# Sorting stage of a two-layer kernel in a new order: transposes four units ahead, scatters over every step, residual in a later stage

## What was changed

In `route`: the transposes of a unit are made four steps ahead instead of three and the query product three instead of two; the query's weight is multiplied in by VectorE as it reads the product (`qw`) instead of being folded into two weight matrices, and ScalarE squares the weighted query where GpSimd multiplied; GpSimd's `roots` comes first in a step, and four scatters stand in every step, in three places between its other work, instead of eight in every second step; some steps of the expert choice are merged (19 instead of 23 small operations for a group) and split over two places; the tables are made inside the last step; the residual `x` is no longer added there, ScalarE copies the sum out of PSUM instead of VectorE adding. The rings become 3 groups of `x`, 7 of `xn` and 7 units of transposes (4, 4 and 6 before); `x` and the experts' weights are loaded along the steps. In `settle`: `x` is loaded again for each unit and VectorE adds it.

```diff
-        steps = range(-4, NU + 2)
+        steps = range(-6, NU + 3)
 # GpSimd
+            def scatter(v, which):
+                q, first = (v - 1) // 2, TB * ((v - 1) % 2)
+                if 0 <= q < GN:
+                    need(g, rt_dve, ROUTE, q, ROUTE)
+                    for i in which:
+                        t, k = (first + i) // TOP, (first + i) % TOP
+                        n = q * TB + t
+                        g.indirect_dma_start(out=rows[:, :], ..., in_=xn[:, q % XN, t], in_offset=None).then_inc(sent[q % XN], 16)
+
             for v in steps:
-                u = v + 2
+                f2 = v + 2
+                if 0 <= f2 < NU:
+                    need(g, zs_dve, 1, f2, 1)
+                    need(g, zq_dve, 3, f2 - 4, 1)
+                    g.tensor_tensor(sums[...], sums[...], eps[...], ALU.add).then_inc(z_pool, 1)
+                    need(g, z_pool, 2, f2, 1)
+                    g.tensor_tensor(roots[...], sums[...], power[...], ALU.pow).then_inc(z_pool, 1)
+                scatter(v, (0, 1))
                 if 0 <= v < NU:
                     hidden_low(v, 0)
-                if 0 <= u < NU:
-                    need(g, r_act, 3, u, 2)
-                    need(g, z_dve, 4, u - 2, 1)
-                    g.tensor_tensor(z2[:, u % 2], q2[:, u % 2], in_tiles(qw2_bc[:], U), ALU.mult).then_inc(z_pool, 1)
-                    g.tensor_tensor(sums[...], sums[...], eps[...], ALU.add).then_inc(z_pool, 1)
+                scatter(v, (2,))
                 # rstd of a later group, as before
+                scatter(v, (3,))
                 if 0 <= v < NU:
                     hidden_low(v, 1)
-                q = (v - 2) // 2
-                if v % 2 == 0 and 0 <= q < GN:
-                    need(g, rt_dve, ROUTE, q, ROUTE)
-                    for t in range(TB):
-                        for k in range(TOP):
-                            g.indirect_dma_start(...).then_inc(sent[q % 4], 16)
-                if 0 <= u < NU:
-                    need(g, z_dve, 4, u, 1)
-                    need(g, z_dve, 4, u - 4, 3)
-                    need(g, z_pool, 3, u, 2)
-                    g.tensor_tensor(roots[...], sums[...], power[...], ALU.pow).then_inc(z_pool, 1)
 # ScalarE, one step: tanh 0; xt_hi of v + 4; hd_hi 0; squares of psR of v + 3; tanh 1; z2; qt_hi; hd_hi 1; acc
+                if 0 <= f3 < NU:
+                    need(a, r_dve, 2, f3, 1)
+                    need(a, zs_dve, 1, f3 - 2, 1)
+                    a.activation(z2[:, f3 % 2], qw[:, f3 % 3], ACT.Square).then_inc(r_act, 1)
-                    a.activation(qsb[:, f2 % 2], psR[:, :, 0:D], ACT.Copy).then_inc(r_act, 1)
+                u = v - 1
+                if 0 <= u < NU:
+                    need(a, b_pe, 1, u, 1)
+                    a.activation(acc[:, u % 2].rearrange("p a b -> p (a b)"), psB[:, 0], ACT.Copy).then_inc(b_act, 1)
 # VectorE, one step: product 0; xt_lo; qs, qn of v + 1; qw, score of v + 3; choose or places; product 1; ...
-                    v.tensor_tensor(acc[:, u % 2], psB[:, 0].rearrange("p (t n) -> p t n", t=U),
-                                    x[:, u // GU % 4, at:at + U], ALU.add).then_inc(b_dve, 1)
+                if 0 <= f3 < NU:
+                    need(v, r_act, 3, f3, 2)
+                    v.tensor_tensor(qw[:, f3 % 3], psR[:, :, 0:D], in_tiles(qw_bc[:], U), ALU.mult).then_inc(r_dve, 1)
+                    v.tensor_tensor(score[...], psR[:, :, D:D + NE], in_tiles(ebias_bc[:], U), ALU.add).then_inc(r_dve, 1)
 # TensorE, one step, before: hidden 0; R (v + 2); Q (v + 1); T (v + 3); counts; hidden 1; B (v - 1); counts
 # TensorE, one step, after:  hidden 0; T (v + 4); R (v + 3); hidden 1; Q (v + 1); counts; B (v - 1); counts
 # settle
-        SD = 4 + 2 + 2 + 6
+        SD = 5 + 2 + 2 + 6
                     sp.dma_start(acc[:, u % 4], part[u]).then_inc(a_in[u % 4], 16)
+                    sp.dma_start(x[:, u % 4], x_dram[u]).then_inc(a_in[u % 4], 16)
...
+                v.tensor_tensor(acc[:, u % 4], acc[:, u % 4], x[:, u % 4], ALU.add).then_inc(s_dve, 1)
+                need(v, s_dve, SD, u, 1)
```

More of the change, by code:

```diff
@@ L162, in route @@
         rstd = sb("rstd", [P, 2, 3, TB])
-        xt = [sb(f"xt_{p}", [P, 6, U, KD, P], F32R) for p in ("hi", "lo")]
-        qsb = sb("qsb", [P, 2, U, D])
-        q2 = sb("q2", [P, 2, U, D])
+        xt = [sb(f"xt_{p}", [P, XT, U, KD, P], F32R) for p in ("hi", "lo")]
+        qw = sb("qw", [P, 3, U, D])
+        junk = sb("junk", [P, 2, U, D])
         z2 = sb("z2", [P, 2, U, D])
@@ L179, in route @@
         work = sb("work", [P, 2, TB, NE])
-        one = [sb(f"one{k}", [P, 2, TB, NE]) for k in range(TOP)]
+        one = sb("one", [P, 2, TOP, TB, NE])
         mask = sb("mask", [P, 2, TB, NE], F32R)
@@ L223, in load_x @@
             def load_x(g):
-                sp.dma_start(x[:, g % 4], x_dram[g]).then_inc(x_in[g % 4], 16)
+                if g < GN:
+                    need(sp, ln_act, TB, g - XR, TB)
+                    sp.dma_start(x[:, g % XR], x_dram[g]).then_inc(x_in[g % XR], 16)
             load_x(0)
             sp.dma_start(raw_q[:], halves(io["wq_cent_t"])).then_inc(small_in[IN_Q], 16)
+            load_x(1)
+            sp.dma_start(qw_bc[:], io["q_w"].partition_broadcast(P)).then_inc(const_in, 16)
             sp.dma_start(ebias_bc[:], io["ebias"].partition_broadcast(P)).then_inc(const_in, 16)
[L229 to L232, removed]
             sp.dma_start(raw_0[:], io["w0_t"].rearrange("q p m -> p q m")).then_inc(small_in[IN_0], 16)
@@ L253, in _ @@
                 if 0 <= u < NU:
-                    need(sp, b_dve, 1, u, 1)
+                    need(sp, b_act, 1, u, 1)
                     sp.dma_start(part[u], acc[:, u % 2]).then_inc(stored[u % 2], 16)
[L256 to L265, removed]
+                if v % 2 == 0 and v >= -4:
+                    load_x((v + 4) // 2 + XR)
+                if v >= 0 and v < 16:
+                    k, q = v // 8, v % 8
+                    cols = slice(q * NE * D // 8, (q + 1) * NE * D // 8)
+                    sp.dma_start(raw[:, k, cols], io["wr_t"][k * P:(k + 1) * P, cols]).then_inc(raw_in, 16)
+                if v == NU:
+                    sp.wait_ge(tb_dve, 13)
+                    for k in range(2):
+                        sp.dma_start(kept.table[0:1, k * 2 * P:(k + 1) * 2 * P].rearrange("a (p h) -> a p h", p=P),
+                                     jobs_u[:, k]).then_inc(tb_in, 16)
+            for r in range(XN):
+                sp.wait_ge(sent[r], 16 * TOP * TB * len(range(r, GN, XN)))
             for e in range(NE):
@@ L361, in rest_of_weights @@
                     a.wait_ge(small_in[i], 16)
-                    for p in range(FH // 2):
-                        a.activation(w[0][:, p], source[:, p], ACT.Copy, scale=qw_col[:, p:p + 1]).then_inc(split_act, 1)
+                    a.activation(w[0][:], source[:], ACT.Copy).then_inc(split_act, 1)
                 a.wait_ge(small_in[IN_1], 16)
@@ L435, in chain @@
                 v.wait_ge(tern_dve, own[0])
-            v.wait_ge(const_pool, POOL_CONST)
-            for to, of in ((before[:], masks[:, 1]), (behind[:], masks[:, 2]), (every[:], masks[:, 3]),
-                           (kept.pick[:], masks[:, 0]), (rank_up[:], counts_i[:, 0:NE]),
-                           (ebase[:], counts_i[:, NE:2 * NE]), (jcol[:], counts_i[:, 2 * NE:2 * NE + 4])):
-                v.tensor_copy(to, of).then_inc(const_dve, 1)
-            v.wait_ge(const_dve, 7)
-            v.wait_ge(split_act, 1)
-            v.tensor_tensor(wq[1][:], raw_q[:], wq[0][:].bitcast(F32), ALU.subtract).then_inc(split_dve, 1)
             def rest_of_weights():
@@ L511, in choose @@
-                route_op(q, 9, v.tensor_reduce(s[:, 3], work[:, r], AX.X, ALU.max))
-                need(v, c_pe, 2, q - 2, 2)
-                route_op(q, 10, v.tensor_tensor(one[0][:, r], in_tiles(rank_up[:], TB), over_tiles(s[:, 3]), ALU.is_equal))
-                route_op(q, 11, v.scalar_tensor_tensor(out=prob[:, r], in0=one[0][:, r], scalar=-2.0, in1=prob[:, r],
-                                                       op0=ALU.mult, op1=ALU.add))
-                route_op(q, 12, v.tensor_reduce(kept.share[1][:, here], prob[:, r], AX.X, ALU.max))
@@ L517, in choose @@
-                route_op(q, 13, v.tensor_tensor(work[:, r], prob[:, r], over_tiles(kept.share[1][:, here]), ALU.is_ge))
-                route_op(q, 14, v.tensor_tensor(work[:, r], work[:, r], in_tiles(rank_up[:], TB), ALU.mult))
-                route_op(q, 15, v.tensor_reduce(s[:, 4], work[:, r], AX.X, ALU.max))
-                route_op(q, 16, v.tensor_tensor(one[1][:, r], in_tiles(rank_up[:], TB), over_tiles(s[:, 4]), ALU.is_equal))
-                route_op(q, 17, v.tensor_tensor(mask[:, r], one[0][:, r], one[1][:, r], ALU.add))
+                route_op(q, 4, v.reciprocal(kept.share[0][:, here], s[:, 1]))
@@ new lines, in choose @@
```

(173 more changed lines are left out.)

248 lines of the change are left out of this document (88 added, 160 removed).

## The program it belongs to

```python
xn = _layernorm(x)
# first layer: test-time-training attention on its initial weights (one chunk), four heads
q = l2_normalize(to_heads(rms_norm(xn @ qkv_w_q.T, q_norm_w)))
o = W1 @ (silu(W0 @ q) * (W2 @ q))
# first layer: 16 routed experts, two for each token, and two shared ones
s = softmax(xn @ centroids.T + expert_biases); vals, idx = top_k(s, 2)
routed = sum_k vals[k] * (xn @ Wr[idx[k]].T + br[idx[k]])
shared = (xn @ (Ws[0] + Ws[1]).T + bs[0] + bs[1]) / 2
x = x + o + (xn + routed + shared)
# second layer: 16-head softmax attention on the RMS norm of layernorm(x),
# plus layernorm(x) @ ternary(weight).T * alpha + bias
```

## Baseline

| | before |
|---|---|
| median of 3 runs | 3546.39 us (3541.33 to 3547.56) |
| profiled execution's own time | 3545.93 us |
| its span | 3544.2 us |
| PE / PEld / DVE / ACT / POOL busy, whole span | 83% / 69% / 60% / 53% / 62% |
| PE busy and granted clock, 324 to 357 us (in `route`) | 17.20 us of 33, 0.50 |
| PE busy and granted clock, 390 to 423 us (in `route`) | 24.21 us of 33, 0.74 |
| PE busy and granted clock, 870 to 960 us (in `experts`) | 80.00 us of 90, 1.00 |
| PE busy and granted clock, 1330 to 3544 us (`phase_b`) | 2182.63 us of 2214, 0.99 |

### Its profile

The page is one execution under the profiler, slowest core; times in us unless marked ns, Lnnn a source line. Parts: engine busy times, 40 slices in busy tenths (PEclk is TensorE's granted clock), DMA queues, the critical chain, the costliest instruction groups (busy, mean ns, idle before and its releaser), DMA issues.

```text
span 3544.2 us, 49805 instructions
## 1 busy us (share of the span) xinstructions
PE 2943.5 (83%) x14674; PEld 2445.8 (69%) x14674; DVE 2127.5 (60%) x3535; ACT 1862.4 (53%) x2716; POOL 2186.5 (62%) x1418
## 2 busy tenths in 40 slices
PE   4655565648853339999999999999999999999997
PEld 4555555646743326788888888888888888888886
DVE  5344444434336666666676667767676666766674
ACT  3222222213212226677777677777777767776674
POOL 3444444442028855777777777777777777777775
PEclk8565656558975559999999999999999999999998
DMA  3111111024556652222322222222222222222221
GB/s 116 48 48 45 48 48 48 31 71 152 176 157 207 195 171 45 61 69 45 73 63 55 69 55 64 72 55 58 72 55 64 69 49 68 73 50 64 69 53 47
DMA packets 257283, 272.73 MB, mean 77 GB/s; under 512 B 96402, under 2 KB 197010, under 8 KB 257171
## 3 DMA queue, kind: packets, MB, share of 16 engines
q1 hardware_dynamic: 244884, 237.78, 25.3%
q0 software_dynamic: 12288, 33.57, 3.0%
HBM read 121.29 MB, written 82.31 MB: 57 GB/s over the span
## 4 chain that ended last, share of the span: by engine, by line
PE 59%; ACT 1%; DVE 1%; DMA 1%; POOL 1%; issue 0%; SPq 0%; POOLq 0%; ACTq 0%; DVEq 0%
PE psV_b L1602 6%; PE psV_b L1607 6%; PE psS_b L1590 6%; PE psS_b L1589 6%; PE psV_b L1603 6%; PE psN_b L1575 6%; PE psY_b L1530 4%; PE psX_b L1530 4%; PE psY_b L1531 3%; PE psY_b L1532 3%; PE psX_b L1532 3%; PE psX_b L1531 3%; POOL pp_lo_b L1321 0%; PE psN_b L1659 0%; DMA xT_lo<-xT_lo_dram 0%
## 5 line engine op out<-in xcount | busy, mean ns | idle before, releaser
L1321 POOL TENSOR_TENSOR pp_lo_b<-pf_b,pp_hi_b 128x1024 fp32r<-128x1024 f32 x512 | 1227.5, 2397 | 605.0 <-ACT pp_hi_b L1363 517.4
L1466 DVE TENSOR_REDUCE negmax_b<-psN_b 128x2 fp32r<-128x1024 f32 x512 | 627.1, 1225 | 387.8 <-PE psN_b L1575 380.0
L1358 ACT ACTIVATE pf_b<-psS_b 128x1024 f32<-128x1024 f32 x512 | 526.0, 1027 | 240.1 <-PE psS_b L1590 237.0
L1589 PE MATMUL psS_b<-qA_b,kA_b 128*128 128x512 f32 x1024 | 405.8, 396 | 6.1 <-DVE qB_b L1481 4.2
L1590 PE MATMUL psS_b<-qB_b,kB_b 68*128 68x512 f32 x1024 | 406.4, 397 | 0.0
L1602 PE MATMUL psV_b<-pp_hi_b,vals_hi_b 128*128 128x512 f32 x1024 | 402.4, 393 | 1.4
L1603 PE MATMUL psV_b<-pp_hi_b,vals_lo_b 128*128 128x512 f32 x1024 | 402.3, 393 | 0.0
L1575 PE MATMUL psN_b<-kA_b,qA_b 128*128 128x512 f32 x1024 | 322.4, 396 | 5.0 <-DVE negmax_b L1466 4.9
L1607 PE MATMUL psV_b<-pp_lo_b,vals_hi_b 128*128 128x512 f32 x1024 | 318.1, 392 | 4.9 <-POOL pp_lo_b L1321 4.9
L1382 ACT ACTIVATE kA_b<-psX_b 64x512 fp32r<-64x512 f32 x256 | 151.7, 593 | 288.5 <-PE psX_b L1532 283.6
L316 POOL TENSOR_TENSOR hd_lo_a<-th_a,hd_hi_a 128x512 fp32r<-128x512 f32 x64 | 81.5, 1274 | 322.3 <-ACT hd_hi_a L383 322.2
(11 more groups left out here) (251 smaller groups left out, 7035.3 us busy)
## 6 DMA issues: line engine op xcount, KB each, us to landing
kA_b<-kA_b SPq DMA_DIRECT2D x128, 256.0 KB, 3.1
qB_b<-qA_b SPq DMA_DIRECT2D x128, 256.0 KB, 2.9
inverse_b<-inverse_dram SPq DMA_DIRECT2D x256, 128.0 KB, 3.0
xs_e<-rows_dram SPq DMA_DIRECT2D x144, 128.0 KB, 2.1
results_dram<-ys_e SPq DMA_DIRECT2D x72, 256.0 KB, 2.4
x_a<-x_dram SPq DMA_DIRECT2D x16, 512.0 KB
part_dram<-acc_a SPq DMA_DIRECT2D x32, 256.0 KB
acc_s<-part_dram SPq DMA_DIRECT2D x32, 256.0 KB
```

Source lines behind the costliest of these rows:

```text
L1321: pool.tensor_tensor(pp[1][:, c], pf[:, c], pp[0][:, c].bitcast(F32), ALU.subtract).then_inc(pl_pool, 1)
L1358: a.activation(pf[:, c], psS[:], ACT.Exp).then_inc(exp_act, 1)
L1466: v.tensor_reduce(negmax[:, n.slot(2), 2 * c:2 * c + 2], psN[:], AX.X, ALU.max, negate=True).then_inc(mx_dve, 1)
L1589: pe.matmul(psS[:, t], kA[:, s, keys], qA[:, s], start=True, stop=False)
```

## Expected

The prediction took GpSimd's order in the sorting stage, with scatters ahead of the power, to set the pace. From 3546 us it took 234 saved, added 12 for filling and draining and 5 for settling: 3329 us, range 3265 to 3405.

## Measured

| | before | after |
|---|---|---|
| median of four runs | 3546.97 us | 3309.16 us (3308.20 to 3310.81) |
| profiled execution's own time, its span | 3545.93, 3544.2 us | 3308.20, 3306.1 us |
| PE / DVE / ACT / POOL busy, whole span | 83 / 60 / 53 / 62% | 87 / 65 / 57 / 65% |
| TensorE busy and granted clock, 120 to 440 us | 188.76 us, 0.61 | 261.05 us, 0.80 |

What follows compares the result with a forecast made beforehand.

Steps and rivals of the forecast that it cites:

- one row of scatters sets the pace: Sorting stage: every second step, eight GpSimd scatters, 11.8 us in all, stand ahead of the power the next query awaits.
- the wait, taken away, leaves 15.9 us for a unit: Sorting stage: without VectorE's wait for the power, a unit takes 22.8 - 6.9 = 15.9 us.
- the rest brings 0.4 us, to 15.5: Sorting stage: longer transpose lead and earlier expert choice take a little more off, giving 15.5 us for a unit.
- VectorE's work about equal: Sorting stage: VectorE's work stays about equal, because the query weight replaces the residual add.
- filling and draining the longer pipeline costs 12 us: Sorting stage's ends: three more steps of filling and draining return about 12 us of the saving.
- the settling stage hides most of the add, at 5 us: Settling stage: the added 0.69 us per unit, 22 us in all, mostly hides; 5 us charged.
- four scatters between the hidden low parts would hold the pace at 22.8 us: Sorting stage: scatters delay the hidden product every step, pace stays 22.8 us, total 3580 us; slower by over 0.2%: 0.03.

## Afterwards

### Why the prediction was right, and which of its terms were off

The forecast was 3329 us with a range of 3265 to 3405 us; measured were 3309.16 us. Its sum was made of four terms, which are judged here after the mechanism that it named.

**That one row of scatters sets the pace: right, and shown.** Before, GpSimd issued the eight scatters of a group in a row in every second step and made the query norm's power behind them; VectorE waited 124.6 us for it in 410 us. This order is the main cause of the measured gain. The kernel before with only the power put ahead of the scatters took 3378.85 us, with only the scatters spread over both steps 3384.26 us, and with both 3372.96 us, against 3548.20 and 3542.46 us for the kernel before beside them: 164 to 170 us, about 70% of the gain. The other way round, the changed kernel with the scatters bunched and the power behind them took 3473.76 us, 165 us more. In the changed kernel the power's place counts most: with the scatters bunched but the power still a step ahead of its reader it took 3332.22 us, only 23 us more.

**That the wait, taken away, leaves 15.9 us for a unit: over-sized.** The prediction took the whole wait of 6.9 us from the pace of a unit, and began at 22.8 us, where the trace has 22.27. The kernel before with only the power put ahead of the scatters and the scatters spread went to 16.8 us, 5.5 us less. The wait did not go to nothing: VectorE still waits 17.3 us in 300 us for the power, 1.0 us for a unit, and TensorE's wait for the experts' mask grew from 25.8 us in 410 us, 1.4 us for a unit, to 34.1 us in 300 us, 1.9 us for a unit.

**That the rest brings 0.4 us, to 15.5: under-sized by far.** From 16.8 us with those two edits the whole change goes to 14.26 us, and the step is 2.6 us for a unit, 79 us over 31 units. The longer lead, the power at the head of the step instead of its end, the sum copied out by ScalarE, the query weight on VectorE and the earlier, split expert choice may share it; no run parts them, and that stays open. The trace shows what goes with it: TensorE's granted clock in 120 to 440 us is 0.61 before, 0.70 with those two edits and 0.80 with all of the change, and TensorE's busy time for a unit is 188.76 x 22.27 / 320 = 13.1 us, 12.9 us and 11.6 us. The prediction had held VectorE's work about equal; its busy time for a unit rose from 137.85 x 22.27 / 320 = 9.6 us to 229.80 x 14.26 / 320 = 10.2 us. The errors in the last two terms have opposite signs, so it is luck that the pace of 15.5 us came near.

**That filling and draining the longer pipeline costs 12 us: over-sized.** The first sum is 3.2 us later, and from the last sum to the first sorted rows it is 1.9 us less. The prediction gave no row for its 4 us for each of three more steps; which of the start's operations overlap was not tried by a run.

**That the settling stage hides most of the add, at 5 us: wrong.** The prediction read VectorE's 72.5 us of waiting there as slack, and took GpSimd's gathers, 5.2 us of a unit, for what fills the stage. The stage took 12.1 us more, over half of the add's 22.2 us, while the 72.5 us stayed. Cut to 2 of 256 columns, with every load of `x` still made, the add gave 15.2 us of the stage back. The waiting is one wait of 2.27 us in each unit, the same before, after and with the add cut: VectorE has written the low part of the transposed rows, and its next operation reads what TensorE makes of it. Work elsewhere in VectorE's order can't go into it, so it counts like busy time. And GpSimd was full before, with its powers and an add beside the gathers: from 1060 to 1280 us it was busy for 187.73 us, and no gap was over 0.3 us. It set a pace of 250.8 / 31 = 8.09 us for a unit. With the add VectorE became the later one: GpSimd waits for its statistics in 24 of 26 units, 8.1 us in 220 us, where it waited 0.6 us before and with the add cut, and a unit takes 262.2 / 31 = 8.46 us. An estimate of VectorE's own pace without the add is 8.46 - 0.69 = 7.8 us, so it had about 0.3 us to spare in each unit, and not 72.5 / 32 = 2.3 us.

**The rival, that four scatters between the hidden low parts would hold the pace at 22.8 us, did not come.** A unit took 14.26 us. (ScalarE rounds the hidden product to a high part, and GpSimd's low part is what is left over.) GpSimd waits 47.4 us in 400 us for ScalarE's high part, before 28 of about 56 low parts, so these at least are not late behind the scatters.

### What to carry to other kernels

Where an engine with an order of its own issues a burst of slow instructions, look at what stands behind the burst and who waits for it: exchanging two blocks, so that the short operation with a waiting reader comes first, gave 169 us here, as much as spreading the burst (164 us). Do not book a wait as gain in full: of 6.9 us for a unit 5.5 us came, and the rest of the gain needed the other parts of the change. Idle time in which an engine waits for the product of what it has itself just written is not room for more work elsewhere in its order: an add of 0.69 us cost 0.4 us of every unit although VectorE stood idle for 2.3 us of each. And an engine's load is the sum of all that it does in a unit, not of its largest group alone.

### What the runs showed of the hardware

Some of VectorE's operations became long where they met GpSimd. Two of them took one steady time before (min / median / max ns, first and last start):

```profile
L545 DVE TENSOR_TENSOR qn_a<-qsb_a,qs_a x32: 691/691/695, 38.6 to 729.7; 128x512 f32<-128x512 f32 x32
L507 DVE TENSOR_TENSOR prob_a<-expo_a,small_a x16: 224/225/226, 53.5 to 734.0; 128x64 f32<-128x64 f32 x16
```

After, they take up to 1.9 us:

```profile
L574 DVE TENSOR_TENSOR qn_a<-qw_a,qs_a x32: 691/1158/1864, 41.1 to 487.4; 128x512 f32<-128x512 f32 x32
L499 DVE TENSOR_TENSOR prob_a<-expo_a,share x16: 224/1472/1861, 42.9 to 476.0; 128x64 f32<-128x64 f32 x16
```

One such meeting in the timeline of after (start us, duration, instruction), first VectorE, then GpSimd:

```profile
319.95 1.62 DVE L574 TENSOR_TENSOR qn_a<-qw_a,qs_a 128x512 f32<-128x512 f32 x1
321.52 0.69 DVE L583 TENSOR_TENSOR qw_a<-psR_a,qw_bc_a 128x512 f32<-128x512 f32 x1
```

```profile
319.75 1.26 POOL L311 TENSOR_TENSOR hd_lo_a<-th_a,hd_hi_a 128x512 fp32r<-128x512 f32 x1 [2.48 <-ACT hd_hi_a L377]
321.18 1.25 POOL L321 DMA_INDIRECT rows_dram<-xn_a,place  x1 [0.16 <-issue]
```

GpSimd's `hd_lo` ends at 321.01 us, and VectorE's `qn` at 321.57, 0.56 us later, as if it had only begun its work when GpSimd was done. `qn` and `prob` read both inputs from SBUF; `qw` and the hidden products read one from PSUM, and their means are 683 and 687 to 688 ns in the same stage. The two groups cost VectorE 37.4 - 32 x 0.691 = 15.3 us and 20.0 - 16 x 0.225 = 16.4 us, 1 us for a unit together. GpSimd's order decides which operations are met: with the scatters bunched at the end of every second step `prob` is back at 225 ns on average, while `qn`, which still meets GpSimd's low part there, takes 1072 ns. The Trainium skill, page "SBUF — State Buffer", section "SBUF: two separate sides", says that a VectorE instruction with two SBUF inputs and a GpSimd instruction that reads SBUF contend for one port pair: the one that starts first holds it for its whole instruction, and the other is blocked. The trace agrees, with 1.62 us where the operation alone takes 0.69 us. The order before had hidden this for `qn`, as VectorE came to it only once GpSimd had finished the power, but not for all: `rstd`, which also reads two inputs from SBUF, took 920 ns (median) before and 164 ns after.
